# A two-layer graph and expert network on eight cores: the calls of TensorE, ScalarE, VectorE and GpSimd in another order

## The diff under test

All four lists are reordered. No load, semaphore, buffer or call is added or taken away, and the loads are issued as before. Ahead of the expert units of layer 0, TensorE takes both transposes of graph B together, `project_own(B)` ahead of `turn(1, A, 0)`, `gather0(B, 0)` ahead of `route0(A, 0)`, and then two up products, two `take_out` and `score_weights` ahead of `turn(1, A, 1)`. VectorE takes `up0_rest(0)` ahead of `normed(1, A, 0)`, and `expert_numbers` and `own(B)` ahead of `up0_rest(1)`. ScalarE rounds both halves of the first up weights together. In the middle, calls of the second layers move by some places among the expert units, as here, and near the end down and up products interleave differently; the last calls of each list are the same. A line of "..." marks what is left out of the diff.

```diff
--- before.py
+++ after.py
@@ -322,8 +322,8 @@
             inv_std(0, A, 0)
             inv_std(0, A, 1)
             inv_std(0, B, 0)
+            inv_std(0, B, 1)
             inv_std(1, A, 0)
-            inv_std(0, B, 1)
             inv_std(1, A, 1)
             bias_parts("b20", b20)
             bias_parts("b21", b21)
@@ -584,91 +584,91 @@
             project_own(A)
             gather0(A, 0)
             turn(0, B, 0)
+            turn(0, B, 1)
             project0(B, 0)
-            turn(0, B, 1)
             gather0(A, 1)
             project0(B, 1)
+            project_own(B)
             turn(1, A, 0)
-            project_own(B)
+            gather0(B, 0)
             route0(A, 0)
-            gather0(B, 0)
             gather0(B, 1)
             turn_first_choice()
+            up_products(0)
+            up_products(1)
+            take_out(0)
+            take_out(1)
+            score_weights()
             turn(1, A, 1)
-            up_products(0)
-            take_out(0)
-            up_products(1)
-            take_out(1)
-            route0(A, 1)
             up_products(2)
             take_out(2)
             up_products(3)
+            down0(0)
             take_out(3)
-            down0(0)
             up_products(4)
+            route0(A, 1)
             take_out(4)
             up_products(5)
-            score_weights()
+            take_out(5)
...
             turn_weights1(B)
+            down1(48)
+            down1(49)
             up_products(55)
             up_products(56)
-            down1(47)
+            down1(50)
+            up_products(57)
+            up_products(58)
+            down1(51)
             bias_products(B)
-            down1(48)
-            up_products(57)
-            down1(49)
-            down1(50)
-            down1(51)
-            up_products(58)
             down1(52)
             down1(53)
+            up_products(59)
             down1(54)
-            up_products(59)
             down1(55)
+            up_products(60)
             down1(56)
+            up_products(61)
             down1(57)
-            up_products(60)
-            up_products(61)
             down1(58)
             up_products(62)
             up_products(63)
@@ -873,11 +873,11 @@
             eng.wait_ge(pool_set, POOL_SET)
             act(table[:, :], half[:, 0:1], ACT.Sigmoid)
 
+            centering()
+            near_weights()
+            whole(0, A, 0)
+            whole(0, A, 1)
             mask_weights()
-            centering()
-            whole(0, A, 0)
-            near_weights()
-            whole(0, A, 1)
             own_weights()
             neighbours(A, 0)
             neighbours(A, 1)
@@ -885,71 +885,69 @@
             neighbours(B, 0)
             whole(0, B, 1)
             up0_rounded(0)
+            up0_rounded(1)
+            neighbours(B, 1)
             whole(1, A, 0)
-            neighbours(B, 1)
             hi(1, A, 0)
-            up0_rounded(1)
             first_choice0()
-            whole(1, A, 1)
             activate(0)
             activate(1)
+            whole(1, A, 1)
+            activate(2)
             hi(1, A, 1)
-            activate(2)
             activate(3)
             activate(4)
             activate(5)
+            up1_rounded(0)
             choice0(A, 1)
...
@@ -1282,84 +1282,84 @@
             own(A)
             narrow_identity()
             layer_stats(0, B, 0)
+            layer_stats(0, B, 1)
             aggregated(A, 0)
             layer_stats(1, A, 0)
-            layer_stats(0, B, 1)
+            up0_rest(0)
             normed(1, A, 0)
             aggregated(A, 1)
             layer_stats(1, A, 1)
             lo(1, A, 0)
-            up0_rest(0)
             best_one(A, 0)
+            expert_numbers()
             normed(1, A, 1)
+            own(B)
             up0_rest(1)
-            own(B)
-            expert_numbers()
+            aggregated(B, 1)
             best_one(A, 1)
             lo(1, A, 1)
             aggregated(B, 0)
...
@@ -1368,18 +1368,18 @@
             lo(3, B, 1)
             best_gap(B)
             add_biases(A)
+            best_two(B)
             accumulate(A, 4)
-            best_two(B)
+            accumulate(A, 5)
             two_weights(B)
-            accumulate(A, 5)
+            accumulate(A, 6)
             weight_parts(B)
             accumulate(B, 0)
-            accumulate(A, 6)
             accumulate(B, 1)
             add_biases(B)
             accumulate(B, 2)
+            accumulate(A, 7, range(0, HT))
             accumulate(B, 3)
-            accumulate(A, 7, range(0, HT))
             accumulate(A, 7, range(HT, NT))
             accumulate(B, 4)
             accumulate(B, 5)
```

More of the change, by code:

```diff
@@ L605, in _ @@
             up_products(3)
+            down0(0)
             take_out(3)
-            down0(0)
             up_products(4)
+            route0(A, 1)
             take_out(4)
             up_products(5)
-            score_weights()
+            take_out(5)
+            down0(1)
+            up_products(6)
+            up_products(7)
             turn_choice0(A, 1)
-            take_out(5)
-            up_products(6)
             take_out(6)
-            down0(1)
-            up_products(7)
             down0(2)
@@ L620, in _ @@
             down0(3)
-            up_products(8)
             down0(4)
             down0(5)
+            up_products(8)
             up_products(9)
             down0(6)
-            up_products(10)
             down0(7)
             turn(1, B, 0)
+            up_products(10)
             up_products(11)
             down0(8)
+            down0(9)
+            route0(B, 0)
+            turn(1, B, 1)
             up_products(12)
-            route0(B, 0)
-            down0(9)
+            down0(10)
             up_products(13)
-            down0(10)
+            route0(B, 1)
+            turn_choice0(B, 0)
             down0(11)
+            up_products(14)
             down0(12)
-            up_products(14)
             up_products(15)
-            turn_choice0(B, 0)
             down0(13)
             down0(14)
+            up_products(16)
             down0(15)
-            turn(1, B, 1)
-            up_products(16)
+            turn(2, A, 0)
             up_products(17)
-            route0(B, 1)
-            turn(2, A, 0)
+            turn_choice0(B, 1)
             down0(16)
             up_products(18)
+            project1(A, 0)
+            up_products(19)
             down0(17)
-            up_products(19)
+            down0(18)
             turn(2, A, 1)
-            project1(A, 0)
+            up_products(20)
+            up_products(21)
             project1(A, 1)
-            up_products(20)
-            turn_choice0(B, 1)
+            down0(19)
             first_score(A)
-            down0(18)
-            down0(19)
-            up_products(21)
+            up_products(22)
             down0(20)
-            up_products(22)
+            down0(21)
+            up_products(23)
+            down0(22)
             gather1(A, 0)
@@ L666, in _ @@
             gather1(A, 2)
-            up_products(23)
             gather1(A, 3)
             up_products(24)
-            down0(21)
-            down0(22)
             up_products(25)
@@ L678, in _ @@
             up_products(28)
-            turn(3, A, 0)
             down0(26)
@@ L682, in _ @@
             down0(27)
-            down0(28)
+            turn(3, A, 0)
             up_products(30)
             turn(3, A, 1)
+            down0(28)
+            up_products(31)
             down0(29)
-            up_products(31)
-            turn(2, B, 0)
             route1(A)
@@ L692, in _ @@
             down0(31)
+            turn(2, B, 0)
             up_products(33)
-            project1(B, 0)
             up_products(34)
@@ L699, in _ @@
             up_products(36)
+            project1(B, 0)
+            project1(B, 1)
             up_products(37)
-            project1(B, 1)
+            up_products(38)
             down1(33)
+            turn_weights1(A)
             first_score(B)
             down1(34)
+            up_products(39)
             down1(35)
             down1(36)
+            up_products(40)
+            gather1(B, 0)
             down1(37)
-            up_products(38)
-            gather1(B, 0)
             gather1(B, 1)
-            up_products(39)
             gather1(B, 2)
             gather1(B, 3)
-            up_products(40)
-            down1(38)
             up_products(41)
             up_products(42)
+            down1(38)
             down1(39)
@@ L722, in _ @@
             turn(3, B, 0)
+            turn(3, B, 1)
             up_products(45)
-            down1(41)
-            turn_weights1(A)
-            turn(3, B, 1)
             up_products(46)
-            up_products(47)
             route1(B)
             bias_products(A)
+            up_products(47)
+            up_products(48)
+            down1(41)
             down1(42)
-            up_products(48)
```

(132 more changed lines are left out.)

## What the kernel has to compute

```python
# adj (16, 512, 512), x (16, 512, 128); all float32
x = x + gnn0(layernorm(x))   # relu(concat(h, (adj / rowsum) @ h) @ W + b)
x = x + ffn0(layernorm(x))   # the one best of 32 experts, each 128 -> 32 -> 128, relu
x = x + gnn1(layernorm(x))   # att = sigmoid(s1[i] + s2[j]) * adj * masks; (att / rowsum) @ h
x = x + ffn1(layernorm(x))   # best two of 8 experts, each 128 -> 256 -> 128, gelu, softmax weights
return x
```

## Where the time went without the edit

| what | value |
|---|---|
| median of 3 runs | 123.16 us (122.68 to 125.13) |
| the profiled execution's own time | 122.9 us |
| its span, slowest core (all: 120.5 to 121.1) | 121.1 us |
| TensorE busy | 114.8 us, 95% |
| TensorE weight loads busy | 105.9 us, 87% |
| VectorE busy | 79.5 us, 66% |
| ScalarE busy | 73.7 us, 61% |
| GpSimd busy | 19.9 us, 16% |
| chain that ended last | TensorE 84%, DMA 7%, VectorE 5% |

### Profiler output for the unedited kernel

The page is one execution under the profiler, slowest core; times in us unless marked ns, Lnnn a source line. Parts: engine busy times, 40 slices in busy tenths (PEclk is TensorE's granted clock), DMA queues, the critical chain, the costliest instruction groups (busy, mean ns, idle before and its releaser), DMA issues.

```text
span 121.1 us, 2493 instructions; the slowest of 8 cores (120.5 to 121.1 us)
## 1 busy us (share of the span) xinstructions
PE 114.8 (95%) x887; PEld 105.9 (87%) x887; DVE 79.5 (66%) x345; ACT 73.7 (61%) x149; POOL 19.9 (16%) x41
## 2 busy tenths in 40 slices
PE   5996899999999999999999999999999999999990
PEld 2486789999999999999989999889988999999990
DVE  0416899999986748798894592886497004858172
ACT  4470461669999999999786685357746552223500
POOL 5220242583220200024220000040020000000000
PEclk9999999999999999999999999999999999999999
DMA  3699999820000000000000000000000000002002
GB/s 118 139 247 286 334 307 313 311 122 0 5 3 0 0 0 5 0 3 0 5 0 0 0 0 5 0 0 0 0 3 3 5 0 0 0 0 88 4 0 87
DMA packets 4428, 7.25 MB, mean 60 GB/s; under 512 B 448, under 2 KB 3776, under 8 KB 4160
## 3 DMA queue, kind: packets, MB, share of 16 engines
q1 hardware_dynamic: 4128, 6.83, 18.6%
q10 hardware_dynamic: 288, 0.26, 0.6%
HBM read 6.56 MB, written 0.52 MB: 59 GB/s over the span
## 4 chain that ended last, share of the span: by engine, by line
PE 84%; DMA 7%; DVE 5%; SPq 1%; issue 1%; DVEq 0%
PE wide_a L504 12%; PE wide_b L504 10%; PE up L350 10%; PE up L352 9%; PE up L351 9%; DMA adj_a<-in_adj 7%; PE wide_a L488 6%; PE wide_b L488 6%; PE wide_b L408 3%; PE wide_a L548 3%; PE wide_b L548 3%; DVE xs_b L1238 2%; PE wide_a L408 2%; PE wide_a L531 1%; PE up L472 1%; PE tr_a L370 1%
## 5 line engine op out<-in xcount | busy, mean ns | idle before, releaser
L853 ACT ACTIVATE hid<-up,later 128x256 f32<-128x256 f32 (+1 forms) x64 | 36.7, 579 | 22.5 <-PE up L352 20.6
L1238 DVE SCALAR_TENSOR_TENSOR xs_b<-wide_b,wsel_b,xs_b 128x128 f32<-128x128 f32 x30 | 8.5, 345 | 13.7 <-PE wide_b L504 13.7
L504 PEld LDWEIGHTS wide_a<-raw_dn,hid 128*128 128x128 f32 x128 | 16.1, 191 | 0.9
L504 PE MATMUL wide_a<-raw_dn,hid 128*128 128x128 f32 x128 | 16.4, 275 | 0.0
L504 PEld LDWEIGHTS wide_b<-raw_dn,hid 128*128 128x128 f32 x120 | 14.2, 192 | 0.4
L504 PE MATMUL wide_b<-raw_dn,hid 128*128 128x128 f32 x120 | 14.4, 275 | 0.0
L296 POOL TENSOR_TENSOR rstd_a<-var_a,half 128x2 f32<-128x2 f32 x8 | 5.7, 715 | 28.2 <-DVE var_a L1041 28.2
L296 POOL TENSOR_TENSOR rstd_b<-var_b,half 128x2 f32<-128x2 f32 x8 | 5.8, 721 | 27.7 <-DVE var_b L1041 27.7
L488 PE MATMUL wide_b<-raw_0dn,hid 128*128 128x128 f32 x64 | 9.3, 276 | 0.0
L488 PE MATMUL wide_a<-raw_0dn,hid 128*128 128x128 f32 x64 | 9.2, 278 | 0.0
L1238 DVE SCALAR_TENSOR_TENSOR xs_a<-wide_a,wsel_a,xs_a 128x128 f32<-128x128 f32 x32 | 9.0, 344 | 0.1
(11 more groups left out here) (255 smaller groups left out, 255.6 us busy)
## 6 DMA issues: line engine op xcount, KB each, us to landing
adj_a<-in_adj SPq DMA_DIRECT2D x2, 512.0 KB, 8.9
adj_b<-in_adj SPq DMA_DIRECT2D x2, 512.0 KB, 10.9
raw_up<-in_w1up SPq DMA_DIRECT2D x1, 1024.0 KB, 13.6
raw_dn<-in_w1dn SPq DMA_DIRECT2D x1, 1024.0 KB, 15.3
raw_0up<-in_w0up SPq DMA_DIRECT2D x1, 512.0 KB, 10.3
raw_0dn<-in_w0dn SPq DMA_DIRECT2D x1, 512.0 KB, 11.6
later<-in_later SPq DMA_DIRECT2D x1, 471.0 KB, 11.3
first<-in_first ACTq DMA_DIRECT2D x2, 128.0 KB, 3.6
```

Source lines behind the costliest of these rows:

```text
L504: return mm(summed_in(g, u // PER_E1, t), hid[:, n % HELD, at], raw_dn[:, u * D:(u + 1) * D], start=start, stop=stop, skip_group_check=True)
L853: act(hid[:, n % HELD, at], up[n % 2][:, at], func, bias=col(bias, u, u + 1), scale=sign).then_inc(hid_ok, 1)
L1238: last = v.scalar_tensor_tensor(xs[g][:, t], summed_in(g, e, t), wsel[g][:, t, e:e + 1], xs[g][:, t], ALU.mult, ALU.add)
```

## Measured

Change in run time: +1.9%.

The kernel after takes 125.39 us (125.33 to 125.42, 4 runs) against 123.16 us before: ratio 1.0194, 95% interval 1.0166 to 1.0222. The ratio is of fast runs alone and so leaves out the 125.13 us among the runs before. Its profiled execution took 125.33 us with a span of 123.5 us, where before it was 122.9 and 121.1 us.

The account below looks back on a forecast made before the run. TensorE was taken as the bound, with only idle time to win: 0.3 to 0.7 us before 20 us, against up to 0.4 us from late feeders. The forecast was 0.4 us gained, 122.7 us, between 121.5 and 124.0 in 8 of 10.

Parts of the forecast that it names:

- The bound: TensorE bounds the kernel where calls move, busy 19.98 and 20.00 of 20 us from 40 to 80; only idle time winnable.
- The step that failed: Before 20 us: TensorE's 0.2 us wait for VectorE's normalized tile is covered by graph B's own projection; part comes back.
- The term that was in the sum: Before 20 us: the rest of the first up weights delays the normalized tile by some 0.6 us.
- the 1.4 us wait for the load: Before 20 us: TensorE's wait for the first half of graph A's adjacency stays, its load issued as before.
- The feared side: Layer changes: late ScalarE and VectorE inputs open half-microsecond waits, about 2 us net, 125.0 us; slower by over 2%: 0.04.
- The copy of graph B's transpose: Before 20 us: TensorE's 0.5 us wait for it shrinks, as graph B's other transpose, about 0.2 us, stands in front.
- VectorE's second rest of the weights: 0.68 us at 21.46, comes about 2.5 us later; TensorE needs it from the fifth unit; just in time or 0.4 late.

## Review

### Why the prediction was wrong

The forecast was 122.7 us, 0.4 us faster, between 121.5 and 124.0 us. It came out at 125.39 us, 2.3 us slower.

**The main cause.** The reordering of the early stage, up to about 27 us, cost 1.3 us: with the early part of all four lists put back, the kernel took 124.05 us instead of 125.39. The largest single part of it is that VectorE takes two calls ahead of graph A's first normalized tile, 0.8 to 1.0 us. The order of everything behind the early stage cost the other 1.0 us.

**The bound was right.** TensorE was said to be the bound, and only its idle time to be winnable. After the change it is busy for 50.00 of 50 us from 65 to 115 us, as before, at full clock, so nothing makes up for an earlier wait.

**The step that failed** was the wait for graph A's first normalized tile. It was to be covered by moving graph B's own projection ahead of the transpose, against 0.6 us of delay by the rest of the first up weights. The wait rose from 0.2 to 0.9 us instead. The delay was mis-sized, mostly by a term that was put at nothing: the statistics of graph B's second half had moved ahead of graph A's aggregation as well. VectorE took the gathered tile at 13.75 us instead of 12.39. Of this, 0.9 us are those statistics and 0.4 us a later start of the gather itself. The term that was in the sum came out smaller on the slowest core, and by another way: VectorE's 0.69 us subtraction was over at 16.82 us, before the tile could start, but GpSimd's power, which the tile also needs, took 1.07 us instead of 0.70 beside it. On the five cores where the rounded up weights came late, VectorE waited at that subtraction instead, up to 0.95 us. The tile was started at 17.40 us instead of 15.68, 1.7 us later, and the own projection covers only 0.9 us of that. With only these two calls of VectorE and one of GpSimd moved in the kernel before, the time was 124.05 us, 1.0 us slower; with them moved back in the kernel after it was 124.62 us, 0.8 us faster.

**A call left out of the sum.** `mask_weights`, 1.06 us on ScalarE, ran at 3.46 us before, where ScalarE had nothing else to do. After, it runs at 8.29 us, ahead of the weights of the own projection, and TensorE and then VectorE's use of that projection stand behind it. The prediction took the 1.4 us wait for the load ahead of the first gather as it stood on the one core of the page. On four of the eight cores before there was no wait for that load at all, and on them a late call on ScalarE goes straight into TensorE's time, 0.4 to 0.5 us up to the first gather. Moved alone into the old kernel, it cost 0.5 us (123.59 against 123.05 us); put back in the kernel after, it gave back 0.4 us (124.99 us).

**A second one on ScalarE.** `near_weights` was moved ahead of the first copy of graph A's transpose and waits for a later product. TensorE waited 0.3 us for that copy on all eight cores after and on none before. No run moved this call alone, so what it costs in the end is not shown.

**The two layer changes.** The feared side was named in the right place: late inputs from ScalarE and VectorE at the layer changes, 125.0 us. It was taken as unlikely, and its size for the layer changes was too large: with the early stage as before and the rest as after, the kernel took 124.05 us, 1.0 us slower, and TensorE had three new short gaps between 52 and 63 us. That 125.0 us lies near the measured time is luck, as more than half of the loss came from the early stage. ScalarE was busy for 18.7 of 20 us from 40 to 60 us, and that row should have moved the range.

**What came out as said.** The copy of graph B's transpose was waited for 0.3 instead of 0.5 us, but the 0.2 us were not won, as TensorE only came sooner to the wait for the normalized tile. VectorE's second rest of the weights was said to come about 2.5 us later and just in time, or up to 0.4 us late; it came 4.1 us later, at 25.54 instead of 21.46 us, and left a gap of about 0.2 us on TensorE. Both are small against 2.3 us.

**The sum.** VectorE's two calls 1.0 us, `mask_weights` 0.5 us and everything behind the early stage 1.0 us, each measured alone against the kernel before, give 2.5 us, against 2.3 measured. The intervals of the ratios reach 0.15 to 0.35 per cent to either side, so a few tenths are open. The 0.3 us behind `near_weights` and the wait of 0.4 us for graph A's second normalized tile, behind `expert_numbers`, were seen in the trace but not tried apart, and they and the 0.2 us that the copy gives back lie within what is open.

The queues work as the Trainium skill tells in "PSUM — Partial Sum Buffer", section "Engine vs sequencer instructions": those of ScalarE, VectorE and GpSimd are strictly first in, first out. The traces agree: in the kernel with `mask_weights` put back, VectorE stood 1.06 us, to 16.82 us, at a subtraction whose input was late, while the normalized tile behind it, which started at 17.43 us, shared nothing with that input.

### What to carry to other kernels

When a list of calls is reordered around a load, look at the call that is moved ahead of a critical one and ask for its own latest input on every core, not only on the slowest: a subtraction of 0.7 us whose input comes from a load held up the critical call by up to 1.06 us of waiting for that input. Follow a chain over all its engines before calling it covered: here VectorE, GpSimd, VectorE and then TensorE. And look at where idle time was filled before: `mask_weights` was free in dead time at the start, and cost 0.4 to 0.5 us where it went.

### What the runs showed of the hardware that was not expected

The 13 warm-up products at the start take different times on the cores of one run. They begin at 1.3 us everywhere, and the first transpose behind them started between 5.77 and 6.84 us before, and between 5.42 and 6.84 us after. In the traces the products start 0.43 us apart at first and about 0.22 us apart later, while the granted clock of the stretch reads 1.00 throughout. The moment of the change differs from core to core, up to the last of the 13. Before the change a core's lead mostly went into its wait for the first adjacency load, and the spans lay within 0.6 us (120.5 to 121.1); after, they lie between 121.8 and 123.5 us, and the slowest core is the one whose products stayed slow to the end. In the profiles of the six kernels of the experiments, too, the slowest core is the one that started its first transpose latest, or one of two that did so within 0.01 us. The metric is the slowest core, and so pays for the latest start of eight where no wait for a load hides it.

GpSimd's power on 256 numbers takes 0.70 us, and 1.07 to 1.15 us where VectorE's subtraction of two 128x512 operands started less than 0.2 us ahead of it: 1.07 us on three of the eight cores after, and 0.70 us on the other five. Where the power started first, neither call was longer: on one core after it began 0.19 us ahead of the subtraction, and on one core of the kernel with `mask_weights` put back 0.06 us ahead, and they took 0.70 and 0.69 us. The Trainium skill, in "SBUF — State Buffer", section "SBUF: two separate sides", tells of a pair of ports that VectorE (with two SBUF inputs) and GpSimd hold one at a time for a whole instruction, where the one that starts first goes first; by that rule a power that starts second would wait for the subtraction's end. The traces agree in direction: on the slowest core after, the subtraction ran on for 0.52 us beside the power, which took 0.37 us longer and ended at 17.37 us, where a start at the subtraction's end would give 17.52 us. They don't show a subtraction that had to wait for a power that started first.
